# A delta-rule kernel on Trainium2: its 64 pipelined steps put into a hardware loop of three steps per turn round

## The chip, the cores and the metric

The kernel runs on one core of one Trainium2 chip. A core has five engines that run their own instruction streams: TensorE (PE, with its weight loads shown as PEld), VectorE (DVE), ScalarE (ACT), GpSimd (POOL) and SyncE (SP), which here issues the DMAs. They meet at semaphores. The metric is the device time of one execution in microseconds (us).

## The reference

A transformer block with adaptive normalisation. An input of 8 x 256 tokens x 256 channels goes through layer norm and a modulation; then attention by a gated delta rule over 32 heads (key width 48, value width 96); then a mixture of 8 experts, 2 per token. The part that this case is about is the delta rule:

```python
def step(S, inp):
    qt, kt, vt, gt, bt = inp
    S = S * jnp.exp(gt)[..., None, None]
    mem = jnp.einsum('bhk,bhkv->bhv', kt, S)
    delta = (vt - mem) * bt[..., None]
    S = S + jnp.einsum('bhk,bhv->bhkv', kt, delta)
    o = jnp.einsum('bhk,bhkv->bhv', qt * scale, S)
    return (S, o)
```

q, k and v come from projections of the normalised tokens, each followed by a causal convolution with 4 taps and a SiLU; the output is normalised, gated and projected back.

## The kernel before

Three stages follow each other, each a block with its own tiles: `prepare` (norms, decays), `delta_rule`, `experts`. Between stages all engines meet.

`delta_rule` cuts its work into 64 steps (`STEPS = NQ * B`): 8 groups q of four heads, and in each the 8 batches b; the index of a step is `it = q * B + b`. Inside a step the 256 tokens are two chunks of 128. The triangular system of each chunk is inverted by merging blocks over 7 levels (`merge1` and `merge2`, in two groups g of four 128 x 128 matrices), and the result is refined in `w0`, `residual` and `delta`.

The steps are pipelined over four turns. Each compute engine calls `turn(a, b, c, d)`: step a is projected, convolved and scored; step b, one earlier, is inverted; step c is solved and its output formed; step d is finished. A turn is 15 halves (`slots`), and the same list of pieces is walked on PE, DVE, ACT and POOL, each of which takes the pieces that it has. Tiles that live from turn to turn have NB = 3 buffers; the buffer is `m = it % NB`.

Nothing in this stage is a loop of the hardware: Python writes all 61 full turns (and three at each end) out into straight code, so that every semaphore value and every buffer address is a constant. An instruction carries one semaphore wait; where two waits stand ahead of one, the other becomes an EVENT_SEMAPHORE instruction of its own, which the sequencer of the engine executes before it reads on.

SP runs two functions: `weights(q)` waits until the projections and gates of the previous group are done (`v_ps`, `g_ps`, `v_ok`) and issues 15 DMAs; `batch(q, b)` waits until step it - 3 has let go of its buffers and issues four (`hb`, `abc`, two for `bcb`). PE's `qk_` of a step waits for the weights (`w_ld`) and for `hb` (`h_ld`).

The other two stages already have small hardware loops: `groups` (line 65) writes turn 0 out and loops over turns 1 to 3 with `eng.Fori`. There, semaphore values and addresses that depend on the turn are computed by register instructions, ALU_OP and FUSED_REGOPS, and COMPARE_BRANCH closes the loop.

```python
def groups(eng, turn):
    turn(0)
    with eng.Fori(1, GROUPS) as g:
        turn(g)
```

Of the kernel before, what the change touches and what calls it, by code (L numbers as in the profile page):

```python
# [12 lines left out]
B, T, D = 8, 256, 256  # L13
# [9 lines left out]
NQ = H // QH  # L23
# [7 lines left out]
NB = 3  # L31
# [20 lines left out]
def wait_apart(eng, sem, value, passed):  # L52

    if isinstance(value, int):
        wait(eng, sem, value)
    else:
        eng.wait_ge(sem, value)
        eng.sem_inc(passed, 1)
# [275 lines left out]
def delta_rule(nc, A, mem, scr):  # L335

    with ExitStack() as ctx:
# [67 lines left out]
        def steps(eng, turn):  # L405
            turn((0, 0), None, None, None)
            turn((1, 1), (0, 0), None, None)
            turn((2, 2), (1, 1), (0, 0), None)
            full = STEPS - 3
            for d in range(full):  # L410
                turn((d + 3, d % NB), (d + 2, (d + 2) % NB), (d + 1, (d + 1) % NB), (d, d % NB))
            d = full
            turn(None, (d + 2, (d + 2) % NB), (d + 1, (d + 1) % NB), (d, d % NB))
            turn(None, None, (d + 2, (d + 2) % NB), (d + 1, (d + 1) % NB))
            turn(None, None, None, (d + 2, (d + 2) % NB))
# [27 lines left out]
        def run(eng, on):  # L443
            steps(eng, lambda a, b, c, d: slots(a, b, c, d, on))

        def nothing(*_):
            return None
# [5 lines left out]
        @block.sync  # L453
        def _(sp):
            sp.dma_start(wo[:], A["Wo"].rearrange("(t p) n -> p t n", p=P)).then_inc(s["c_ld"], 16)
            sp.dma_start(gw[:], A["gnorm_w"]).then_inc(s["c_ld"], 16)

            sp.wait_ge(s["set_ok"], 6)

            def weights(q):  # L460
                wait_apart(sp, s["v_ps"], q * B * 2, s["passed_sp"])
                wait_apart(sp, s["g_ps"], q * B * 2, s["passed_sp"])
                wait_apart(sp, s["v_ok"], q * B * VT, s["passed_sp"])
                for k in range(KT):
                    for n, name in enumerate(("Wq", "Wk")):
                        sp.dma_start(wqk[:, k, 2 * n:2 * n + 2, :].rearrange("p a (h d) -> p (a h) d", h=2)[:, :, 0:DK],
                                     A[name][k * P:(k + 1) * P, bass.ds(q * (QH * DK), QH * DK)]
                                     .rearrange("p (h d) -> p h d", d=DK)).then_inc(s["w_ld"], 16)
                for wt, name in ((wv, "Wv"), (wg, "Wg")):
                    sp.dma_start(wt[:], A[name][:, bass.ds(q * QV, QV)].rearrange("(k p) n -> p k n", k=KT)  # L470
                                 ).then_inc(s["w_ld"], 16)
                for n, name in enumerate(("conv_q_w", "conv_k_w")):
                    for h in range(QH):
                        sp.dma_start(cw[64 * (h % 2):64 * (h % 2) + DK, 2 * n + h // 2, :],
                                     A[name][bass.ds(q * (QH * DK) + h * DK, DK), :]).then_inc(s["w_ld"], 16)
                sp.dma_start(cw[:, 2 * PAIRS:, :], A["conv_v_w"][bass.ds(q * QV, QV), :].rearrange("(t p) k -> p t k", p=P)
                             ).then_inc(s["w_ld"], 16)

            def batch(q, b):
                it = q * B + b  # L480
                m = it % NB

                if not isinstance(it, int) or it >= NB:
                    wait_apart(sp, s["g_ps"], (it - NB + 1) * 2, s["passed_sp"])
                    wait_apart(sp, s["dec_ok"], (it - NB + 1) * U, s["passed_sp"])
                    wait_apart(sp, s["kqb_ok"], (it - NB + 1) * PAIRS, s["passed_sp"])

                wait_apart(sp, s["h_ld"], it * 16, s["passed_sp"])
                wait_apart(sp, s["a_ld"], it * 16, s["passed_sp"])
                wait_apart(sp, s["b_ld"], it * 32, s["passed_sp"])  # L490
                sp.dma_start(hb[:, m], mem["hT"][:, :, bass.ts(b, T)]).then_inc(s["h_ld"], 16)
                sp.dma_start(abc[:, m], scr["a"][b, bass.ds(q * QH, QH), :].partition_broadcast(P)).then_inc(s["a_ld"], 16)
                for side in range(2):
                    src = scr["b"][b, bass.ds(q * QH, QH), :].rearrange("(a s) t -> s a t", s=2)[side]
                    sp.dma_start(bcb[64 * side:64 * side + 64, m], src.partition_broadcast(64)).then_inc(s["b_ld"], 16)

            weights(0)
            for b in range(B):
                batch(0, b)
            for q in range(1, NQ):  # L500
                weights(q)
                for b in range(B):
                    batch(q, b)
            sp.wait_ge(s["acc_ok"], STEPS * CH + 1)

# [846 lines left out]
```

## Time and profile before

| | |
|---|---|
| median of 3 runs | 2898.83 us (2896.83 to 2899.85) |
| the profiled execution | 2896.83 us, of which the span of the trace is 2895.0 us |
| busy: PE, DVE, ACT, POOL | 2585.6, 2278.5, 1761.1, 597.1 us |
| first delta-rule matmul, last accumulation of the stage | at 131.6 us and at 2471.5 us |
| one full turn | 35.74 us |
| instruction records in the trace | 61565 |

The span is the stretch between the first and the last record of the trace. Busy time leaves out register, branch, semaphore and DMA-issuing instructions; those are found by source line, with their duration, and a q behind the engine's name (PEldq, DVEq, SPq). An idle stretch is put down to whoever released it.

### The profile page before, as it was taken

The numbers are of one execution on the slowest core, as the hardware profiler recorded it, in microseconds if no ns is written. First come the engines' busy times: TensorE is split into PE (matmuls) and PEld (weight loads), VectorE is DVE, ScalarE is ACT, GpSimd is POOL, SyncE is SP. The second block draws the span as 40 slices with busy tenths as digits, with TensorE's granted clock in tenths as the row PEclk, the third lists the DMA queues.
The fourth block names the chain that finished last, engine by engine and source line by source line (L and its number), as shares of the span: only waits on it lengthen the run. The fifth ranks groups of instructions, "written<-read, shape, count | busy, mean of one in ns | idle before, by whom it ended". The sixth has DMA issues, their size and how long they took to land. (4 is left out here: it accounts for less than half of the span.)

```text
span 2895.0 us, 61565 instructions
## 1 busy us (share of the span) xinstructions
PE 2585.6 (89%) x22496; PEld 2151.4 (74%) x22496; DVE 2278.5 (79%) x5647; ACT 1761.1 (61%) x4019; POOL 597.1 (21%) x733
## 2 busy tenths in 40 slices
PE   1289999999999999999999999999999998578787
PEld 0168888888888888888888888888888887345445
DVE  3479999988999999999999999999999996143334
ACT  1157777777777777777777777777777775121111
POOL 0022222222222222222222222222222221000000
PEclk6589999999999999999999999999999999789888
DMA  2300010001000100010002000200020000200000
GB/s 89 103 27 27 14 56 27 27 14 56 27 27 14 56 27 27 14 56 30 30 8 69 27 27 1 69 27 27 2 69 27 27 2 1 89 29 0 29 29 7
DMA packets 93536, 95.26 MB, mean 33 GB/s; under 512 B 31217, under 2 KB 82106, under 8 KB 93250
## 3 DMA queue, kind: packets, MB, share of 16 engines
q1 hardware_dynamic: 93250, 91.44, 10.2%
q8 instruction: 180, 2.95, 0.4%
q14 instruction: 106, 0.87, 0.1%
HBM read 72.10 MB, written 2.54 MB: 26 GB/s over the span
## 5 line engine op out<-in xcount | busy, mean ns | idle before, releaser
L711 DVE TENSOR_TENSOR dr_w<-dr_ps,mask 128x512 bf16<-128x512 f32 x768 | 522.2, 680 | 175.8 <-PE dr_ps L521 175.7
L725 DVE SCALAR_TENSOR_TENSOR dr_y<-dr_ps,dr_cw,dr_y 128x255 f32<-128x255 f32 (+2 forms) x1344 | 573.0, 473 | 28.6 <-ACT dr_y L850 22.0
L840 ACT CAST dr_tn<-dr_ps 128x512 bf16<-128x512 f32 x640 | 375.3, 586 | 152.6 <-PE dr_ps L534 152.6
L843 ACT CAST dr_tt<-dr_ps 128x512 bf16<-128x512 f32 x768 | 460.6, 600 | 1.1 <-PE dr_ps L541 1.1
L625 PE MATMUL dr_ps<-dr_w,dr_am 128*128 128x96 f32 x3072 | 416.4, 279 | 2.5 <-ACT dr_w L902 2.5
L625 PEld LDWEIGHTS dr_ps<-dr_w,dr_am 128*128 128x128 f32 x3072 | 377.1, 192 | 10.5 <-ACT dr_w L902 3.0
L541 PE MATMUL dr_ps<-dr_tt,dr_w 128*128 128x128 bf16 x3072 | 297.8, 219 | 69.4 <-DVE dr_w L711 69.4
L521 PE MATMUL dr_ps<-dr_tn,dr_b 128*128 128x128 bf16 x3072 | 297.0, 219 | 0.0
L534 PEld LDWEIGHTS dr_ps<-dr_w,dr_tt 128*128 128x128 bf16 x2560 | 186.4, 98 | 141.3 <-issue 70.0
L547 PE MATMUL dr_ps<-dr_hb,dr_wqk 128*128 128x256 f32 x1024 | 254.6, 392 | 22.2 <-DMA dr_hb<-hT 22.2
L541 PEld LDWEIGHTS dr_ps<-dr_tt,dr_w 128*128 128x128 bf16 x3072 | 204.1, 98 | 81.2 <-DVE dr_w L711 80.5
L534 PE MATMUL dr_ps<-dr_w,dr_tt 128*128 128x128 bf16 x2560 | 249.0, 220 | 7.1 <-DVE dr_w L711 5.9
L944 POOL TENSOR_TENSOR dr_sq<-dr_qk 128x256 f32<-128x256 f32 x128 | 78.4, 613 | 716.4 <-ACT dr_qk L860 716.4
L734 DVE TENSOR_TENSOR_SCAN dr_dec<-dr_abc,const 128x128 f32<-128x128 f32 x512 | 223.6, 497 | 0.0
L547 PEld LDWEIGHTS dr_ps<-dr_hb,dr_wqk 128*128 128x128 f32 x1024 | 187.6, 193 | 43.6 <-issue 22.6
L767 DVE SCALAR_TENSOR_TENSOR dr_am<-dr_ps,dr_gam,dr_dec 128x256 f32<-128x256 f32 x512 | 216.8, 474 | 3.2 <-PE dr_ps L608 3.2
L968 POOL TENSOR_TENSOR dr_fo<-dr_vo,dr_nhalf 128x4 f32<-128x4 f32 x128 | 130.2, 1017 | 397.3 <-DVE dr_vo L805 397.3
L960 POOL TENSOR_SCALAR_AFFINE_SELECT dr_b<-dr_b 128x512 bf16<-128x512 bf16 x128 | 94.5, 738 | 546.4 <-ACT dr_b L892 546.4
L521 PEld LDWEIGHTS dr_ps<-dr_tn,dr_b 128*128 128x128 bf16 x3072 | 204.0, 98 | 0.0
L547 PE MATMUL dr_ps<-dr_hb,dr_wv 128*128 128x256 f32 x768 | 198.3, 395 | 1.0 <-DVE dr_y L725 1.0
L902 ACT COPY dr_w<-dr_ps 128x384 f32<-128x384 f32 x384 | 188.5, 491 | 9.4 <-PE dr_ps L625 9.3
L690 PE MATMUL dr_ps<-dr_wo,dr_oT 128*128 128x256 f32 x768 | 193.1, 388 | 1.0 <-ACT dr_oT L928 1.0
(187 smaller groups left out, 4729.6 us busy)
## 6 DMA issues: line engine op xcount, KB each, us to landing
dr_abc<-scr_a SPq DMA_DIRECT2D x64, 512.0 KB, 4.1
dr_hb<-hT SPq DMA_DIRECT2D x64, 256.0 KB, 2.5
dr_bcb<-scr_b SPq DMA_DIRECT2D x128, 64.0 KB, 3.3
ex_modb<-scr_mod SPq DMA_DIRECT2D x4, 1024.0 KB, 6.6
dr_wo<-in_Wo SPq DMA_DIRECT2D x1, 3072.0 KB, 11.2
dr_wv<-in_Wv SPq DMA_DIRECT2D x8, 384.0 KB, 4.0
dr_wg<-in_Wg SPq DMA_DIRECT2D x8, 384.0 KB, 4.0
p_x<-in_x SPq DMA_DIRECT2D x4, 512.0 KB, 6.8
```

Source lines behind the costliest of these rows:

```text
L521: last = pe.matmul(ps[:, (X0, X1)[g], (u % QH) * P:(u % QH + 1) * P], b16[:, m, u, :], id16[:] if l == 0 else tn[:, u, :], start=True, sto ...
L534: last = pe.matmul(ps[:, (X2, X1)[g], (u % QH) * P:(u % QH + 1) * P], tt[:, u, :], w16[:, u, :], start=True, stop=True)
L541: last = pe.matmul(ps[:, (X0, X2)[g], (u % QH) * P:(u % QH + 1) * P], wt[:, u, :], id16[:] if l == 0 else tt[:, u, :], start=True, stop=True)
L547: last = pe.matmul(ps[:, bank, off:off + T], wt(k), hb[:, m, k, :], start=(k == 0), stop=(k == KT - 1))
L625: last = pe.matmul(ps[:, bank, h * DV:(h + 1) * DV], wt(h), x[:, h * DV:(h + 1) * DV], start=(start and h == 0), stop=(h == QH - 1), skip_ ...
L690: last = pe.matmul(ps[:, CO, 0:D], oT[:, t, :], wo[:, (it // B) * VT + t, :], start=(t == 0), stop=(t == VT - 1))
L711: v.tensor_tensor((tn if l == 0 else w16)[:, us, :], ps[:, (X0, X1)[g], :].rearrange("p (u n) -> p u n", u=QH), bc(mask[:, l, :], 1, QH), ...
L725: v.scalar_tensor_tensor(y[:, slot, x:T], ps[:, (A0, A1)[n % 2], off:off + T - x], cw[:, t, TAPS - 1 - x:TAPS - x], y[:, slot, x:T], ALU.m ...
L734: v.tensor_tensor_scan(dec[:, u, :], abc[:, m, h, c * P:(c + 1) * P], ident, 0.0, ALU.mult, ALU.add).then_inc(s["dec_ok"], 1)
L767: ins = v.scalar_tensor_tensor(am[:, m, u], ps[:, (A0, A1)[side], a * 2 * P:(a + 1) * 2 * P].rearrange("p (n t) -> p n t", n=2), gam[:, m, ...
L840: act.copy(tn[:, us, :], ps[:, (X2, X1)[g], :].rearrange("p (u n) -> p u n", u=QH)).then_inc(s["tn_ok"], 1)
L843: act.copy(dst, ps[:, (X0, X2)[g], :].rearrange("p (u n) -> p u n", u=QH)).then_inc(s["tt_ok"], 1)
```

## The change

The 61 full turns become a loop over 20 rounds of three turns (so that the buffer of a step is still a constant within the round), and one turn behind it. This holds for PE, DVE, ACT and POOL, since all four go through `steps`. On SP the loop over groups and the loop over batches inside it become hardware loops. No work on data is added or taken away.

```diff
             full = STEPS - 3
-            for d in range(full):
+            loops = full // NB
+            with eng.Fori(0, loops) as i:
+                for m in range(NB):
+                    d = i * NB + m
+                    turn((d + 3, m), (d + 2, (m + 2) % NB), (d + 1, (m + 1) % NB), (d, m))
+            for d in range(loops * NB, full):
                 turn((d + 3, d % NB), (d + 2, (d + 2) % NB), (d + 1, (d + 1) % NB), (d, d % NB))
...
             for b in range(B):
                 batch(0, b)
-            for q in range(1, NQ):
+            with sp.Fori(1, NQ) as q:
                 weights(q)
-                for b in range(B):
+                with sp.Fori(0, B) as b:
                     batch(q, b)
```

## Rows read from the trace of the kernel before

**Rows 1.** The page, the whole span in 40 slices: busy tenths, PE's granted clock

```profile
PE   1289999999999999999999999999999998578787
DVE  3479999988999999999999999999999996143334
PEclk6589999999999999999999999999999999789888
```

**Rows 2.** Busy time by stretch: us, PE, PEld, DVE, ACT, POOL (x instructions), clock, DMA, GB/s

```profile
443.62:479.37 35.75, 34.53 (x337) 30.23 (x336) 32.40 (x81) 26.02 (x60) 9.05 (x11) 1.00 0.09 27
2590.00:2689.00 99.00, 82.53 (x260) 48.87 (x260) 36.52 (x98) 19.10 (x33) 2.40 (x3) 0.88 0.07 22
```

**Rows 3.** Waits from 700 to 2300 us: waiter, releaser: us in total, times, longest

```profile
DVE dr_w L711 <- PE dr_ps L521: 115.3, 134, 1.7
...
PE dr_ps L541 <- DVE dr_w L711: 47.2, 44, 1.1
```

**Rows 4.** The DMA queues from 700 to 1700 us: packets, MB, share of time

```profile
q8 instruction: 77, 1.26, 0.5%
q14 instruction: 45, 0.37, 0.1%
```

**Rows 5.** The DMA queues from 2690 to 2790 us, inside the loop of `experts`, all of them

```profile
q1 hardware_dynamic: 1328, 2.10, 6.3%
```

**Rows 6.** Line 65 (`Fori` of `groups`): ns min/median/max, first and last start

```profile
L65 DVEq COMPARE_BRANCH  x6: 50/60/80, 57.9 to 2890.4; - x6
...
L65 PEldq COMPARE_BRANCH  x6: 76/214/226, 59.2 to 2884.7; - x6
```

**Rows 7.** Line 474, DMAs of under 1 KB: us from issue to landing

```profile
DMA to landing us min/median/max: 1.6/2.5/3.9
```

**Rows 8.** Timeline round the start of a turn: start, us, engine, line, op

```profile
696.48 0.50 PE L620 MATMUL dr_ps<-const,dr_vT 128*128 128x128 f32 x3
...
697.21 1.96 PE L547 MATMUL dr_ps<-dr_hb,dr_wqk 128*128 128x256 f32 x8
697.56 0.54 DVE L776 TENSOR_TENSOR dr_rhs<-dr_ps,dr_nrm 128x384 f32<-128x384 f32 x1
...
698.02 0.68 DVE L711 TENSOR_TENSOR dr_tn<-dr_ps,mask 128x512 bf16<-128x512 f32 x1
...
699.01 0.39 PE L541 MATMUL dr_ps<-id,dr_tn 128*128 128x128 bf16 x4
```

**Rows 9.** One turn (1200 to 1235.74 us): semaphore instructions of lines 49 and 519

```profile
L49 DVEq EVENT_SEMAPHORE  x14: 21/21/21, 1202.0 to 1234.2; - x14
L49 PEldq EVENT_SEMAPHORE  x10: 51/51/51, 1202.7 to 1233.5; - x10
L519 PEldq EVENT_SEMAPHORE  x10: 51/51/51, 1206.4 to 1230.6; - x10
```

**Rows 10.** Register instructions of the loop of `experts`, by line, on DVE and PE

```profile
L1208 DVEq ALU_OP  x15: 40/40/45, 2602.7 to 2817.1; - x15
L1209 DVEq FUSED_REGOPS  x18: 46/46/53, 2601.0 to 2819.6; - x18
L1209 DVEq EVENT_SEMAPHORE  x6: 21/21/21, 2503.6 to 2520.9; - x6
L1205 DVEq FUSED_REGOPS  x12: 69/72/82, 2592.5 to 2793.0; - x12
L1070 PEldq FUSED_REGOPS  x6: 37/44/52, 2588.6 to 2828.8; - x6
```

**Rows 11.** Timeline of PEld in `experts`: turn 0 (straight), then turn 1 (loop)

```profile
2497.51 0.50 PEld L1087 LDWEIGHTS ex_ps<-ex_fT,ex_W 128*128 128x128 f32 x2 [1.18 <-ACT ex_fT L1171]
...
2521.74 2.02 PEld L1095 LDWEIGHTS ex_ps<-ex_W,ex_gT 128*128 128x128 f32 x10 [1.72 <-DVE ex_gT L1210]
...
2596.55 0.50 PEld L1087 LDWEIGHTS ex_ps<-ex_fT,ex_W 128*128 128x128 f32 x2 [1.18 <-ACT ex_fT L1171]
...
2620.69 2.02 PEld L1095 LDWEIGHTS ex_ps<-ex_W,ex_gT 128*128 128x128 f32 x10 [1.65 <-DVE ex_gT L1210]
```

**Rows 12.** Timeline from 1200 us: a hand-over from DVE to PE

```profile
1205.70 0.66 DVE L711 TENSOR_TENSOR dr_w<-dr_ps,mask 128x512 bf16<-128x512 f32 x1
...
1206.41 0.31 PEld L534 LDWEIGHTS dr_ps<-dr_w,dr_tt 128*128 128x128 bf16 x4
```

**Rows 13.** The page's costliest groups: line, engine, op, x count | busy us, mean ns

```profile
L534 PE MATMUL dr_ps<-dr_w,dr_tt 128*128 128x128 bf16 x2560 | 249.0, 220 | 7.1 <-DVE dr_w L711 5.9
```

**Rows 14.** Timeline of SP's queue at the change of a group, and landing of `dr_hb`

```profile
684.74 0.39 SPq L466 DMA_DIRECT2D dr_wqk<-in_Wq  x1
...
692.87 0.63 SPq L491 DMA_DIRECT2D dr_hb<-hT  x1
```

**Rows 15.** The same for tile `dr_hb` from 684 to 700 us

```profile
DMA to landing us min/median/max: 2.5/2.5/2.5
```

**Rows 16.** Timeline of SP's queue in `experts`, turn 0 (straight) and turn 2 (loop)

```profile
2485.86 0.47 SPq L1056 DMA_DIRECT2D ex_modb<-scr_mod  x1
2486.38 0.47 SPq L1058 DMA_DIRECT2D ex_xg<-in_x  x1
...
2691.69 0.38 SPq L1056 DMA_DIRECT2D ex_modb<-scr_mod  x1
2692.27 0.38 SPq L1058 DMA_DIRECT2D ex_xg<-in_x  x1
```

## The prediction

> **What bounds the kernel now.** I read the page's 40 slices first. From the fourth to the thirty-third slice PE shows 9 tenths and the granted clock 9 [rows 1]: this is the delta rule, and PE is its bound. The table by stretch says how tightly: in one turn of 35.75 us PE is busy 34.53 us, DVE 32.40, ACT 26.02 and POOL 9.05, at a clock of 1.00 [rows 2]. The reader is to see that PE has 1.2 us of idle per turn and DVE 3.3 us, so that whatever makes both late by a microsecond has nowhere to go. The waits say where the idle time lies: between 700 and 2300 us PE waits 44 times for DVE's last mask of a turn, 47.2 us in all, and DVE waits 134 times for PE, 115.3 us in all [rows 3]. 1600 us are 44.8 turns of 35.74 us, so that is once a turn (1.07 us) and three times a turn (0.86 us each). The two engines hand work to each other all the time, and often just in time: DVE ends a mask at 1205.70 + 0.66 = 1206.36 and PE loads it at 1206.41 [rows 12].
>
> So I look at what the change puts in front of instructions: the branch that closes a round, register instructions ahead of the waits, and a slower SP.
>
> **The branch back.** Of 20 rounds, 19 end in a taken branch, on each compute engine. Where the loop's code stays in the engine's buffer the price is that of the loops in the other stages: COMPARE_BRANCH took at most 226 ns on PE and 80 ns on DVE [rows 6], and from 2690 to 2790 us, inside such a loop, the queues list no instruction fetch at all [rows 5]. By that, 19 x 0.226 = 4.3 us if nothing hid it. The Trainium skill, "Advanced Engine Details and Errata", Control Flow Timing, gives about 108 ns for a compare-and-branch; 19 of those would be 2.1 us, and the trace's PE is twice as slow and its DVE faster.
>
> But is this loop of that kind? In 1000 us of straight delta rule (28 turns of 35.74 us) PE's fetch queue moved 77 packets, 1.26 MB: 16.4 KB each, 2.75 packets a turn, so three turns are 8.3 packets or 135 KB. The other engines' queue moved 45 packets, 0.37 MB, 13 KB a turn, 40 KB for three [rows 4]. A turn of `experts` has 260 matmuls and 260 loads on PE against 337 and 336 [rows 2], so its body is 0.77 of a delta turn, about 35 KB. The loop shown to need no fetch is a quarter of the new one, and register instructions are still to be added. Whether 135 KB are still there when the branch goes back, the trace can't show; I take it that they are not. The Trainium skill, "Runtime: NRT & Kernel Launch", Instruction fetch mechanics, says that instruction memory is a FIFO of 32 KiB for most engines and 128 KiB for PE, refilled in order, and that a taken branch to a target outside the current window stops until the target has been fetched; by that rule PE and DVE miss at each of the 19 branches, and the change is a loss.
>
> The price of a miss is one fetch. The nearest rows are small DMAs: 1.6, 2.5 or 3.9 us from issue to landing [rows 7]. With PE's branch of 0.2 us the median gives 2.7 us. Part of it is covered. On DVE, the last instruction of a turn (L776) waits for PE's transposes, done at 696.48 + 0.50 = 696.98; the sequencer can be past it and at the branch about then, and the next turn's first instruction (L711) starts at 698.02 [rows 8]: cover 1.0 us. PE needs that mask at 699.01, when DVE has had it since 698.70: another 0.3 us. So 2.7 - 1.0 - 0.3 = 1.4 us are exposed; PE's own fetch runs beside it and has a cover of the same kind (its transposes L620 wait for nothing late, and eight matmuls of 0.24 us follow at 697.21). I take 1.5 us a round: 19 x 1.5 = 28 us. Ends: 4 us (nothing is fetched) and 19 x (3.9 + 0.2) = 78 us (slowest landing, no cover).
>
> **Register instructions.** A value that depends on the round must be computed: ALU_OP or FUSED_REGOPS, 40 to 72 ns on DVE, 37 to 52 ns on PE [rows 10]. I count in the code about 101 waits a turn on PE and 85 on DVE. Most should cost nothing: in `experts` PE went from its first load of line 1087 to that of line 1095 in 24.23 us in the straight turn and in 24.14 us in the loop, register instructions and all [rows 11]. The cover is what an engine still has queued, here 34.5 and 32.4 us of work a turn. It is gone where the sequencer stands in a separate wait and the engine runs dry. Such waits are 14 a turn on DVE (21 ns) and 20 on PE (51 ns) [rows 9]. In the loop of `experts` line 1209 has 6 EVENT_SEMAPHORE in turn 0 and none later, but FUSED_REGOPS [rows 10]: the register instruction carries the wait. So on PE 44 ns take the place of 51 and nothing is added; on DVE 46 to 72 ns take the place of 21, some 40 ns more, 14 times a turn. Since PE picks up DVE's masks within 0.05 us [rows 12] I count half of them: 7 x 0.04 = 0.28 us a turn, 60 turns: 17 us. Ends: 0 (DVE's 3.3 us of idle take it), and PE starved in its densest part, the merges (four matmuls in 0.39 us [rows 8], one alone 0.22 [rows 13], so 57 ns for each further one): 51 of its waits x 44 ns = 2.2 us a turn, 135 us.
>
> **SP.** The buffers of a batch are asked for three steps ahead, so a slower SP hides there. At the seven changes of group it can't: the weights may not be overwritten before the last gate, so the first DMA goes out at 684.74, `hb` behind the 15 weight DMAs at 692.87 [rows 14], and lands 2.5 us later, at 695.4 [rows 15]; PE's `qk_` starts at 697.21 [rows 8]. Cover: 1.8 us. With registers, the gap between two DMAs is 2692.27 - 2692.07 = 0.20 us, in straight code 0.05 us [rows 16]: 0.15 more, x 16 = 2.4 us, and some 0.3 us for the waits and the loop. 2.7 - 1.8 = 0.9 us, x 7 = 6 us. Ends: 0, and twice the price per DMA: (5.1 - 1.8) x 7 = 23 us. Queued behind a late `hb` on PE is everything of the turn, and DVE and ACT wait for PE.
>
> **Sum.** 28 + 17 + 6 = 51 us on the profiled execution: 2896.83 + 51 = 2948 us. The median of the runs is 2.0 us above that execution, so 2950 us.
>
> **Rivals.**
> *PE starves (+120 us and more).* PE is 97% busy, so its sequencer may have little in hand; then 2.2 us a turn and the branches make 2.2 x 60 + 28 + 6 = 166 us, 3065 us. For it: hand-overs within 0.05 us. Against: between the merges lie fp32 matmuls, eight in 1.96 us [rows 8], in which the sequencer can gain, and the loop of `experts` lost nothing. It decides if register instructions ahead of a group take longer than the group before it.
> *Nothing to see (within 6 us).* The branch stays in the buffer and the sequencers run ahead: 4.3 us at most, hidden behind what is queued. For it: the small loop fetches nothing [rows 5]. Against: the 135 KB.
> *Faster.* PE's 20 separate waits a turn become register instructions of 44 ns for 51: 20 x 7 ns x 60 = 8 us less, 2891 us. It needs PE's waits to be the only exposed thing, DVE's 40 ns hidden and no fetch at the branch; it is lost once a branch costs 0.45 us.
>
> **How the numbers follow.** The forecast's case (+15 to +120 us) gets 0.62, PE starving 0.16, nothing to see 0.10, a small loss of 6 to 15 us 0.06, faster 0.06. The predicted time is that of the first, 2950 us. Its own range is 2914 to 3019. The range of 8 in 10 leaves out faster, half of nothing to see and the far end of starving: 2899 to 3070. 0.2% (6 us) is about what a measurement of this kernel can tell from no change: faster 0.06, same 0.10, slower 0.84.
>
> **What would show it.** In the profile after: fetch packets between 700 and 1700 us about as many as before (a resident loop would show none); COMPARE_BRANCH 19 times, and behind it, every third turn, an idle stretch of about 1.5 us on DVE or PE that is missing in the two turns between; turns without the branch longer by 0.3 us; a DMA wait in front of L547 seven times. Wrong if all three turns of a round are longer by a microsecond or more (starvation), if every third turn is late by more than 3 us, or if they are all 35.74 us.

## The result: 3083 us, slower by 6.4%, and the profile after

| | before | after |
|---|---|---|
| median (range) | 2899.34 us (2896.83 to 2900.23, 4 runs) | 3083.47 us (3077.23 to 3088.94, 4 runs) |
| span of the profiled execution | 2895.0 us | 3086.7 us |
| busy: PE, DVE, ACT, POOL | 2585.6, 2278.5, 1761.1, 597.1 us | 2650.6, 2285.6, 1761.1, 591.9 us |

The ratio of after to before is 1.0637, 95% interval 1.062 to 1.0653: 184 us more. The forecast of 2950 us and its range up to 3070 us both missed it. PE is 65 us *busier*, though it has the same matmuls; that is the first hint that not all of the loss is waiting.

The page of after answers [rows 1]: PE's slices fall from 9 tenths to 8 or 9 in turn over the whole stage.

```profile
PE   1389899999898898898898898898898899587887
PEclk6699999999999999999999999999999999798888
```

To see how the loss is spread I take the time from the first matmul of L552 in one turn to that in the next (L547 before). Before, these are 35.74 or 35.75 us in all but three of 62 turns, and 35.97 at most. After, they repeat in threes. Over the 19 rounds that end in a taken branch the means are 43.32 us for the turn with the branch (42.12 to 44.45), 38.00 us for the one behind it and 35.77 us (median) for the third. So a round costs 7.57 + 2.25 = 9.8 us more, 19 rounds 187 us, and that is the loss (from the first of these matmuls to the last, 62 turns, it takes 2404.6 us against 2216.4; the profiled executions differ by 192 us, the medians by 184). The first line below is a third turn of a round, with the columns of [rows 2]; the others are pieces of 2 us round a branch:

```profile
1207.55:1243.32 35.77, 34.55 (x338) 30.17 (x336) 32.48 (x82) 26.00 (x61) 8.97 (x12) 1.00 0.09 28
1278.00:1280.00 2.00, 0.73 (x7) 0.50 (x7) 1.95 (x6) 1.05 (x3) 1.02 (x1) 1.00 0.06 12
1280.00:1282.00 2.00, 0.00 (x0) 0.00 (x0) 0.00 (x0) 0.18 (x1) 1.23 (x2) 0.65 0.00 0
1282.00:1284.00 2.00, 0.77 (x6) 0.56 (x6) 0.92 (x3) 0.00 (x0) 0.00 (x0) 0.50 0.05 12
1284.00:1286.00 2.00, 0.64 (x3) 0.43 (x4) 0.67 (x3) 0.29 (x1) 0.00 (x0) 0.50 0.00 0
1286.00:1288.00 2.00, 2.00 (x6) 1.55 (x6) 0.00 (x0) 0.19 (x1) 0.00 (x0) 0.50 0.00 0
1288.00:1290.00 2.00, 2.00 (x11) 1.54 (x10) 0.00 (x0) 0.40 (x2) 0.00 (x0) 0.50 0.04 8
1290.00:1292.00 2.00, 2.00 (x20) 1.99 (x18) 1.09 (x2) 0.99 (x4) 0.00 (x0) 0.79 0.00 0
```

The reader is to see two things. The third turn is what a turn was before, register instructions and all. Behind the branch PE does nothing in a whole piece of 2 us, then works at a granted clock of 0.50, that is at 1.2 instead of 2.4 GHz, until 1290 us.

The line of the loop (L411) shows what the branch takes, on each engine (columns as in [rows 6], whose PE branch took 214 ns):

```profile
L411 PEldq COMPARE_BRANCH  x20: 79/4648/5784, 340.6 to 2566.3; - x20
...
L411 DVEq COMPARE_BRANCH  x20: 55/63/80, 341.3 to 2566.9; - x20
```

The middle of the three durations is the median: 4.65 us on PE, 63 ns on DVE, and 45 ns on ACT and on POOL. The shortest on PE, 79 ns, is the 20th branch, which is not taken. By these records PE alone stops, but DVE stops too. The same line from 1270 to 1290 us, one branch, has for each engine the branch and behind it the first register instruction of the new round:

```profile
L411 PEldq COMPARE_BRANCH  x1: 3702/3702/3702, 1278.3 to 1278.3; - x1
...
L411 DVEq COMPARE_BRANCH  x1: 63/63/63, 1279.0 to 1279.0; - x1
...
L411 ACTq COMPARE_BRANCH  x1: 45/45/45, 1279.6 to 1279.6; - x1
L411 ACTq FUSED_REGOPS  x1: 68/68/68, 1279.9 to 1279.9; - x1
...
L411 POOLq COMPARE_BRANCH  x1: 45/45/45, 1280.5 to 1280.5; - x1
L411 POOLq FUSED_REGOPS  x1: 50/50/50, 1280.7 to 1280.7; - x1
L411 DVEq FUSED_REGOPS  x1: 98/98/98, 1281.9 to 1281.9; - x1
L411 PEldq FUSED_REGOPS  x1: 68/68/68, 1282.1 to 1282.1; - x1
```

ACT and POOL go on 0.3 and 0.2 us after their branch. DVE goes on 2.9 us after it (2.8 to 4.5 us over the 19 branches): its stop lies *behind* the record of the branch, PE's inside it. The timeline of the same place (columns as in [rows 8], idle time and its releaser in brackets):

```profile
1278.36 0.50 PE L625 MATMUL dr_ps<-const,dr_vT 128*128 128x128 f32 x3
...
1282.35 0.60 PE L526 MATMUL dr_ps<-id,dr_b 128*128 128x128 bf16 x4 [3.49 <-issue]
...
1282.75 0.37 PE L630 MATMUL dr_ps<-dr_rhs,dr_tf 128*128 128x96 bf16 x2
...
1285.33 0.34 PE L630 MATMUL dr_ps<-dr_rhs,dr_tf 128*128 128x96 bf16 x2 [2.22 <-issue]
...
1285.70 3.78 PE L552 MATMUL dr_ps<-dr_hb,dr_wqk 128*128 128x256 f32 x8
...
1290.13 1.43 PE L630 MATMUL dr_ps<-dr_w,dr_am 128*128 128x96 f32 x8
...
1291.40 0.49 PE L688 MATMUL dr_ps<-const,dr_og 128*128 128x128 f32 x3
```

and the same instructions one turn earlier, where no branch is:

```profile
1242.59 0.50 PE L625 MATMUL dr_ps<-const,dr_vT 128*128 128x128 f32 x3
...
1242.93 0.39 PE L526 MATMUL dr_ps<-id,dr_b 128*128 128x128 bf16 x4
...
1243.32 1.96 PE L552 MATMUL dr_ps<-dr_hb,dr_wqk 128*128 128x256 f32 x8
...
1246.50 0.49 PE L688 MATMUL dr_ps<-const,dr_og 128*128 128x128 f32 x3
```

Start against start, the loss of this round divides up with nothing left over. From L625 to L526: 3.99 us instead of 0.34, 3.65 more, the branch of 3.70 us with no cover at all. From L526 to L552: 3.35 instead of 0.39, 2.96 more, of which 2.22 is a *second* stop in the middle of four matmuls of L630, six matmuls behind the head of the loop, and 0.74 the slow clock and small gaps. From L552 to L688: 5.70 instead of 3.18, 2.52 more, matmuls at the low clock (the eight of L552 3.78 us for 1.96, those of L630 1.43 for 1.08, when the clock was coming back). Sum 9.13 us; the two turns took 42.38 and 38.28 us, 9.12 more than twice 35.77. This branch was a short one (3.70 us, the median 4.65), which is why this round is below the mean of 9.8 us. The clock's part, 0.74 + 2.52 = 3.3 us a branch, also accounts for PE's 65 us more of busy time, 3.4 us for each of 19 branches.

The waits over the same 1600 us as [rows 3] say the same. 1600 us hold 13.7 rounds of 117 us, and the two stops are there once a round:

```profile
DVE dr_tn L716 <- PE dr_ps L526: 130.5, 29, 6.4
...
PE dr_ps L526 <- issue: 57.5, 13, 5.6
...
PE dr_ps L546 <- DVE dr_w L716: 47.7, 41, 1.2
...
PE dr_ps L630 <- issue: 30.2, 13, 2.9
```

DVE's wait at L716 for PE in the tile `dr_tn` is new (29 times, before once). PE's wait for DVE (47.2 us before) hardly changed, 1.16 us each time for 1.07: the hand-overs within a turn hardly suffered.

PE's fetch queue from 700 to 1700 us, against 77 packets in [rows 4]:

```profile
q8 instruction: 93, 1.52, 0.7%
```

At 35.75 us a turn 1000 us held 28.0 turns, now 25.6, which at 2.75 packets a turn are 70. So 23 packets in 8.5 rounds are extra, 2.7 a round: the loop fetches its whole code in each round, and more. What the rest of it is, experiments 7 and 8 show.

### The profile page after: what moved, and what is told of

Same layout as the page of the kernel before. It is cut to its first block and busy times, and to the rows that moved or that the text cites. A ratio compares the mean times of both kernels' runs of the same rounds, so it can differ in the third digit from the quotient of the medians.

```text
span 3086.7 us, 71844 instructions
## 1 busy us (share of the span) xinstructions
PE 2650.6 (86%) x22496; PEld 2187.0 (71%) x22496; DVE 2285.6 (74%) x5647; ACT 1761.1 (57%) x4019; POOL 591.9 (19%) x733
## 5 line engine op out<-in xcount | busy, mean ns | idle before, releaser
L716 DVE TENSOR_TENSOR dr_w<-dr_ps,mask 128x512 bf16<-128x512 f32 x768 | 523.2, 681 | 170.5 <-PE dr_ps L526 167.6
L630 PE MATMUL dr_ps<-dr_w,dr_am 128*128 128x96 f32 x3072 | 421.9, 281 | 2.5 <-ACT dr_w L907 2.5
L630 PEld LDWEIGHTS dr_ps<-dr_w,dr_am 128*128 128x128 f32 x3072 | 382.8, 194 | 11.0 <-ACT dr_w L907 3.0
L552 PE MATMUL dr_ps<-dr_hb,dr_wqk 128*128 128x256 f32 x1024 | 287.7, 430 | 23.7 <-DMA dr_hb<-hT 22.7
L526 PE MATMUL dr_ps<-dr_tn,dr_b 128*128 128x128 bf16 x3072 | 297.1, 219 | 0.0
L552 PEld LDWEIGHTS dr_ps<-dr_hb,dr_wqk 128*128 128x128 f32 x1024 | 207.4, 213 | 56.6 <-issue 27.6
L716 DVE TENSOR_TENSOR dr_tn<-dr_ps,mask 128x512 bf16<-128x512 f32 x128 | 88.1, 688 | 188.3 <-PE dr_ps L526 185.7
L855 ACT ACTIVATE dr_y<-dr_ps,dr_cw 128x256 f32<-128x256 f32 x256 | 107.2, 470 | 173.5 <-PE dr_ps L552 173.5
L526 PEld LDWEIGHTS dr_ps<-dr_tn,dr_b 128*128 128x128 bf16 x3072 | 203.9, 98 | 0.0
L552 PE MATMUL dr_ps<-dr_hb,dr_wv 128*128 128x256 f32 x768 | 198.3, 395 | 1.2 <-DVE dr_y L730 1.2
```

Source lines behind the costliest of these rows:

```text
L526: last = pe.matmul(ps[:, (X0, X1)[g], (u % QH) * P:(u % QH + 1) * P], b16[:, m, u, :], id16[:] if l == 0 else tn[:, u, :], start=True, sto ...
L552: last = pe.matmul(ps[:, bank, off:off + T], wt(k), hb[:, m, k, :], start=(k == 0), stop=(k == KT - 1))
L630: last = pe.matmul(ps[:, bank, h * DV:(h + 1) * DV], wt(h), x[:, h * DV:(h + 1) * DV], start=(start and h == 0), stop=(h == QH - 1), skip_ ...
L716: v.tensor_tensor((tn if l == 0 else w16)[:, us, :], ps[:, (X0, X1)[g], :].rearrange("p (u n) -> p u n", u=QH), bc(mask[:, l, :], 1, QH), ...
```

## The experiments

All times below are medians; the kernel before ran beside each group of experiments, and ratios are to it (2899.65 us for experiments 1, 4, 7 and 8, 2898.3 for 2, 3, 5 and 6, 2899.41 for 9 to 12). In all of them SP's loops stay rolled.

**1. Which engine's branch? PE straight, the others in the loop.**

```diff
-            with eng.Fori(0, loops) as i:
-                for m in range(NB):
-                    ...
+            if eng is not nc.tensor:
+                with eng.Fori(0, loops) as i:
+                    for m in range(NB):
+                        ...
+            else:
+                for d in range(loops * NB):
+                    turn((d + 3, d % NB), (d + 2, (d + 2) % NB), (d + 1, (d + 1) % NB), (d, d % NB))
```

> PE's 61 full turns are straight code again; DVE, ACT, POOL and SP keep their loops. Theory A, PE alone pays: its COMPARE_BRANCH took 4648 ns in the median after the change, those of DVE, ACT and POOL 63, 45 and 45 ns. Then this runs in 2894 to 2908 us, no engine has a branch of over 0.1 us and every turn takes 35.8 us. Rival B, the other engines' code is fetched too and only hides behind PE's stall: 19 times 1 to 3 us stay, 2920 to 2955 us. Rival C, register instructions ahead of the waits of DVE and ACT: every turn longer by 0.3 us or more, from 2918 us.

Measured: 2949.88 us, ratio 1.0178 (1.0161 to 1.0195), 50 us over before. With PE out of the loop, 134 us of the 184 are gone, but not all: another engine's branch has a price of its own. The loop's line from 1108 to 1116 us (here L412) and the timeline behind it show whose:

```profile
L412 DVEq COMPARE_BRANCH  x1: 63/63/63, 1110.2 to 1110.2; - x1
...
L412 DVEq FUSED_REGOPS  x1: 98/98/98, 1113.8 to 1113.8; - x1
```

```profile
1110.29 1.96 PE L556 MATMUL dr_ps<-dr_hb,dr_wqk 128*128 128x256 f32 x8
...
1113.99 0.69 DVE L720 TENSOR_TENSOR dr_tn<-dr_ps,mask 128x512 bf16<-128x512 f32 x1 [2.81 <-issue]
...
1114.74 0.40 PE L550 MATMUL dr_ps<-id,dr_tn 128*128 128x128 bf16 x4 [2.50 <-DVE dr_tn L720]
```

DVE's sequencer stops for 3.6 us (1110.2 to 1113.8), DVE is idle for 2.8, and PE waits 2.5 us for the mask. The turn with the branch takes 38.34 us in the mean, the others 35.77: 2.6 x 19 = 49 us.

**2. DVE alone in the loop** (condition `eng is nc.vector`).

> DVE alone runs the loop; PE, ACT and POOL keep straight code (SP's loops stay rolled). If the 50 us of the kernel with PE straight (2949.9 us) are DVE's branch, this gives 2944 to 2953 us, and behind each of DVE's 19 branches its next register instruction starts 2.8 to 3.8 us late. If they come from ACT's or POOL's loop or from SP's, it gives under 2930 us.

Measured: 2949.2 us, ratio 1.0172 (1.0156 to 1.0187). The same 50 us without ACT and POOL: they are DVE's. Turn with the branch 38.45 us, 2.7 x 19 = 51 us.

**3. ACT and POOL alone in the loop** (condition `eng in (nc.scalar, nc.gpsimd)`).

> ACT and POOL alone run the loop (SP's loops stay rolled); PE and DVE are straight. If ACT's and POOL's rounds are small enough to be there when the branch goes back (their next register instruction came 0.2 to 0.3 us behind the branch), this takes as long as the kernel before, 2896 to 2904 us. If each taken branch costs its engine a fetch whatever the size of the body, ACT, which hands rows to PE in every turn, makes it 2920 us or more.

Measured: 2901.02 us, ratio 1.0007 (0.9998 to 1.0016): nothing that can be told from no change. The turns with a branch take 35.76 us. The other engines' fetch queue from 700 to 1700 us falls from 45 packets [rows 4] to 23:

```profile
q14 instruction: 23, 0.19, 0.1%
```

So the rounds of ACT and POOL are not fetched anew. With SP's loops alone rolled (experiment 5) it moved 43, so 20 packets of 8.2 KB in 28 turns, 5.9 KB a turn, are the code of the two together. The 23 packets that stay are then DVE's in straight code, some 20 KB for three turns.

**4. PE alone in the loop** (condition `eng is nc.tensor`).

> Only PE's full turns are a loop; DVE, ACT and POOL are straight again, SP keeps its loops. Theory A: all of the loss stays, 3075 to 3095 us, with 19 branches of some 4.6 us on PE. Rival B (stalls of several engines in a row): 3000 to 3060 us. Rival C: the part of the loss that is PE's register instructions; turns without a branch would be longer than 35.8 us.

Measured: 3083.0 us, ratio 1.0639 (1.0621 to 1.0657): all of the loss. PE's 184 and DVE's 50 us don't add, since both stop at the same branch and DVE is back first (1281.9 against 1282.1 us above). The smaller stall is covered by the larger.

**5. SP alone.** The compute engines straight, only SP's two loops rolled.

> Only SP's loops over groups and batches are rolled, the compute engines are straight. My prediction counted 6 us for it (0 to 23). The trace of the changed kernel shows no DMA wait in front of L552 at the changes of group, so I now expect 0: 2896 to 2903 us. If SP's registers do cost, it is over 2905 us.

Measured: 2900.67 us, ratio 1.0003 (0.9994 to 1.0012). SP's loops cost nothing that can be told from no change.

**6. Is it a price of the branch or of the loop? Six turns in a round.** 10 rounds, 9 taken branches, as many turns from the loop (60).

```diff
-            loops = full // NB
+            loops = full // (2 * NB)
             with eng.Fori(0, loops) as i:
-                for m in range(NB):
-                    d = i * NB + m
+                for k in range(2 * NB):
+                    d, m = i * (2 * NB) + k, k % NB
                     turn((d + 3, m), (d + 2, (m + 2) % NB), (d + 1, (m + 1) % NB), (d, m))
-            for d in range(loops * NB, full):
+            for d in range(loops * 2 * NB, full):
```

> The whole change with six turns in a round instead of three: 10 rounds, 9 taken branches. If the loss is a price per taken branch (9.9 us each), it is 9 x 9.9 = 89 us: 2980 to 2995 us. If it were a price of the loop's code volume or of the turns (fetching, register instructions), it would stay near 3083 us, since as many turns run from the loop; if a branch over twice the distance cost twice as much, also.

Measured: 2988.66 us, ratio 1.0313 (1.0297 to 1.0329), 90.4 us over before: 10.0 us for each of 9 branches. The loss goes with the number of taken branches, not with the code run from the loop nor with the distance of the branch:

```profile
L411 PEldq COMPARE_BRANCH  x10: 79/4150/4923, 445.8 to 2460.9; - x10
```

**7. The second stop: the loop's first instruction at the start of a block.** The builder can place the head of a loop in a chosen slot of a block, the piece of code that is fetched at a time.

```diff
-            with eng.Fori(0, loops) as i:
+            with nc.Fori(0, loops, engines=OrderedEngineSet([eng.engine]), head_slot={eng.engine: 0}) as i:
```

> The changed kernel with the first instruction of each engine's loop placed at the start of a fetch block of 256 instructions. Theory A with two fetches: the first stop is the block that holds the head, the second, 2.2 us six matmuls later, the next block, since the head lies near the end of its block. With the head at a block's start the first stop stays at 4.6 us, the second is gone or hidden, and the clock has less to lose: 2.2 us and some of the 2 to 3 us of slow matmuls, 19 times, so 3000 to 3045 us. Rival: the second stop has another cause (a late operand), 3075 to 3090 us.

Measured: 3028.28 us, ratio 1.0443 (1.0423 to 1.0463), 55 us less than the change. In the waits from 700 to 2300 us the first stop is still there, and no wait for issue at L631 (L630 of after) is listed any more:

```profile
PE dr_ps L527 <- issue: 62.0, 14, 5.2
```

Timeline behind a branch:

```profile
1256.71 0.60 PE L527 MATMUL dr_ps<-id,dr_b 128*128 128x128 bf16 x4 [3.54 <-issue]
1257.11 0.53 PE L631 MATMUL dr_ps<-dr_rhs,dr_tf 128*128 128x96 bf16 x4
1257.43 2.76 PE L553 MATMUL dr_ps<-dr_hb,dr_wqk 128*128 128x256 f32 x6
```

So the second stop hung on where the head lies in its block: moved to the start of one, the loop has it no more. The four matmuls of L631 run through, and L553 starts 0.72 us behind L527 instead of 3.35. PE's fetch queue over the whole execution, after and in this run:

```profile
q8 instruction: 233, 3.82, 0.5%
...
q8 instruction: 214, 3.51, 0.5%
```

These are 19 packets fewer, one for each taken branch. A round costs 6.6 us (means 40.59 and 37.48) instead of 9.8: 3.2 less, of which the stop is 2.2.
```diff
-            with eng.Fori(0, loops) as i:
+            with nc.Fori(0, loops, engines=OrderedEngineSet([eng.engine]), hint_back_edge=True) as i:
```

> The changed kernel with a prefetch hint at the head of each round that names the branch at its end (one BRANCH_PREFETCH_HINT per round and engine). Theory A: PE's branch waits because the code at its target is asked for only when the branch is taken. With the hint it falls from 4.6 us to under 0.5 us; if the second stop of 2.2 us, six matmuls behind the head, goes too, 2900 to 2912 us; if it stays, with its part of the clock's loss, 2940 to 2990 us. If the branch's time is not a fetch, 3083 us as before.

Measured: 2919.86 us, ratio 1.007 (1.0053 to 1.0087), between the two ranges expected: 164 of the 184 us are back. The branch is cheap again, and so are the pieces around it:

```profile
L412 PEldq BRANCH_PREFETCH_HINT  x20: 31/36/50, 231.1 to 2287.1; - x20
...
L412 PEldq COMPARE_BRANCH  x20: 88/357/385, 340.0 to 2394.5; - x20
```

Apart from the hint the program is the changed kernel; the stops are gone, and so are packets. PE's fetch queue over the whole execution:

```profile
q8 instruction: 196, 3.21, 0.5%
```

That is 37 fewer than the 233 without the hint, two for each of 19 branches (with six turns in a round, 196 against 213, again two for each of 9). It is still 16 more than the 180 of the straight code, so PE's loop does not stay in its buffer: the code is fetched in every round, but the head is asked for in time. With the slot's one packet and one stop (experiment 7), this shows that the loss was the fetch behind the branch.

**9. Hint and head at slot 0 together.**

> The whole change with the prefetch hint ahead of the branch and the loop's first instruction at slot 0 of its block. The hint alone left 0.56 us in the turn with the branch (36.32 for 35.76 us) and 20 us in all. If what is left is a second fetch behind the head, as without the hint, this gives about 2905 us and all turns 35.76 us. If it is the taken branch itself (0.36 us on PE) and its pieces, it stays at 2915 to 2922 us.

Measured: 2916.07 us, ratio 1.0059 (1.0045 to 1.0073), within the interval of the hint alone. The turn with the branch stays at 36.3 us, so what the hint leaves is not a second stop.

**10. Hint with six turns in a round.**

> The prefetch hint, with six turns in a round: 9 taken branches. If the 20 us that the hint leaves are a price per branch (1.1 us each), it is 10 us: 2907 to 2912 us. If they are a price of running from the loop at all, it stays at 2918 us or more.

Measured: 2909.16 us, ratio 1.0033 (1.0021 to 1.0045): 9.8 us over before, half of the hint's 20. What is left goes with the branches as well, as far as the noise lets one say.

**11 and 12. Hint on PE alone (the others straight), and hint on the others alone (PE straight).**

> PE alone runs the loop, with the prefetch hint; DVE, ACT and POOL are straight (SP's loops stay rolled). Against 3083.0 us for the same without the hint. If what the hint leaves is PE's, it gives 2914 to 2921 us as in the kernel with the hint on all engines; if DVE's, 2900 to 2906 us.

> The mirror of the one before: PE straight; DVE, ACT and POOL in the loop with the prefetch hint. Against 2949.9 us for the same without the hint. If the hint hides DVE's fetch as it hid PE's and the rest was PE's, it takes as long as the kernel before: 2897 to 2904 us. If DVE keeps a part of its stall, it is 2910 to 2921 us.

Measured: PE alone 2913.71 us, ratio 1.005 (1.0036 to 1.0064); the others alone 2901.72 us, ratio 1.0008 (0.9999 to 1.0017). So 14 of the 20 us are PE's: its turn with the branch takes 36.33 us, 0.58 more, 11 us in 19 rounds, most of it the branch of 0.36 us. DVE's stall is gone: its next instruction starts 0.2 us behind the branch. In the kernel with PE straight and the hint on the others, the queues from 700 to 1700 us list no fetch but PE's:

```profile
q1 hardware_dynamic: 31430, 30.61, 10.1%
q8 instruction: 77, 1.26, 0.5%
```

That is worth a second look. With the hint DVE fetches nothing in these 1000 us, so its buffer seems to hold the round of three turns; without the hint it stopped at each branch (3.6 us at the one above), and fetched (with DVE alone in the loop the other engines' queue moved 64 packets in these 1000 us, against 45 before). A round of six turns is not held: with the hint the other engines' queue moved 64 packets.

No version was faster than the kernel before. Two loops cost nothing that can be measured: ACT and POOL as they are, and DVE, ACT and POOL with the hint.

## Why the prediction was wrong

The direction was right, at 0.84; the size was not: 51 us were forecast and 184 came, beyond the range.

**The branch back** is the step that failed, as the term of the sum that was mis-sized: 28 us forecast, 187 measured, beyond its own upper end of 78. That PE's branch must fetch its target was taken rightly. For DVE it was taken from a size that was not DVE's: the 40 KB for three turns are those of DVE, ACT and POOL together, and DVE's part is some 20 KB (experiment 3). DVE stopped all the same. The Trainium skill, "Runtime: NRT & Kernel Launch", Instruction fetch mechanics, has a taken branch outside the window wait until its target is fetched. Experiments 4 and 8 agree for PE (4.65 us at the branch, 0.36 with the hint). DVE's stop of 3.6 us in experiment 1 looks the same, but its round of 20 KB is below the 32 KiB that the prediction took from there, and with the hint nothing was fetched; why it stopped is not shown. The prediction's error was to say "the price of a miss is one fetch" and to take for it the median of small DMAs, 2.5 us [rows 7]. Four things were wrong in it, and the loss is PE's in all four:
- One miss took 4.65 us on PE (3.5 to 5.8), and DVE's stop 2.8 to 4.5 us in the changed kernel; the slowest small DMA was 3.9.
- The cover of 1.3 us was worked out for DVE. PE has none: its branch stands directly behind the transposes (L625, L620 before), and the stop of 3.70 us moved the next matmul by 3.65. The prediction gave PE "a cover of the same kind" without a row for PE's sequencer; it was 0.
- A second fetch, 2.2 us, followed six matmuls later. The same section of the skill gives blocks of 16 KiB as the unit of a refill, and the 16.4 KB a packet of PE's queue in [rows 4] are in line with that (the other engines' packets are of 8.2 KB). A head near the end of a block would need a second one at once. Where the head lay was not read, but with it at a block's start experiment 7 had no second stop and one packet fewer at each branch.
- The clock. Here PE stopped for 3.5 us and came back at 0.50 of its clock, and the matmuls up to 1291.4 us took 3.3 us more (0.74 + 2.52 above). The prediction had no term for it, though a slower clock was there to be seen wherever PE had been idle (the first slices of [rows 1], 5 to 6 tenths, and 0.88 in `experts` [rows 2]).

By the measured sizes the sum would have been 19 x (4.65 + 2.2 + 3.3) = 193 us, near the 187 measured.

For DVE alone the term was nearer: 1.4 us exposed were forecast, 2.6 were measured (3.6 us of stop for 2.7). It is hidden behind PE's stall, as experiment 4 shows. The low price that "Advanced Engine Details and Errata", Control Flow Timing, of the Trainium skill gives for a compare-and-branch, about 108 ns, holds for none of PE's taken branches here: 4648 ns without and 357 ns with the hint. DVE's, ACT's and POOL's records are below it (63, 45 and 45 ns), and DVE's leaves out its stop.

**Register instructions**: 17 us forecast, nothing measured. The third turn of a round takes 35.77 us against 35.74, 1 to 2 us in all, and its busy times are near those of [rows 2]. In one such turn DVE has 7 waits by a separate semaphore instruction at line 49 and 7 ALU_OPs there, for 14 of the first before [rows 9] (on PE 8 of the 10 stay, where the prediction put register instructions in their place):

```profile
L49 DVEq ALU_OP  x7: 40/40/40, 1207.6 to 1238.9; - x7
L49 DVEq EVENT_SEMAPHORE  x7: 21/21/21, 1208.5 to 1240.9; - x7
```

The lower end, 0, was the right one; the hand-overs within 0.05 us [rows 12] did not mean that the sequencer was at its limit. The rival in which PE starves falls with it: its time (3065 us) is near what was measured, but for another reason; the third turn of a round would have been long as well.

**SP**: 6 us forecast, nothing measured where SP's loops were the only change (experiment 5). At a change of group its first DMA goes out at 409.66 and `hb` at 419.25, 9.6 us later; over the seven changes these are 9.45 to 9.97 us, against 7.57 to 8.43 before. So the loop cost 1.8 us in the mean where 2.7 were forecast, and the cover of 1.8 us was just enough:

```profile
409.66 0.41 SPq L471 DMA_DIRECT2D dr_wqk<-in_Wq  x1
...
419.25 0.71 SPq L496 DMA_DIRECT2D dr_hb<-hT  x1
```

It is not always enough. In the kernel with the hint one change of group took 10.9 us, and PE waited for `hb`; the eight matmuls behind it took 3.64 us instead of 1.96:

```profile
1279.19 3.64 PE L553 MATMUL dr_ps<-dr_hb,dr_wqk 128*128 128x256 f32 x8 [1.36 <-DMA dr_hb<-hT]
```

The signs that the prediction named came out so: fetch packets "about as many as before": more, 93; 19 branches with an idle stretch of 1.5 us: the stretch is there, at 3.5 and 2.2 us; longer turns between: not there; seven DMA waits: not there in the changed kernel, one of 1.4 us with the hint. Its own condition for being wrong, "if every third turn is late by more than 3 us", is what happened (7.6 us).

What stays open: 6 us of what the hint leaves when all four engines are in the loop (20, of which PE accounts for 14), of which the profiled execution shows 3.8 in the two turns round that late `hb`; and why DVE fetched at the branch without the hint a round that its buffer seems to hold.

## What to carry to other kernels

Before a long body goes into a hardware loop, ask for each engine how large a round is (the fetch packets of a stretch give its size), and don't take a small one for safe: DVE's 20 KB stopped at each branch. Price a stop on the bounding engine by three terms: the fetch, with no cover unless a row shows one, a second fetch if the head is not at the start of its block, and the matmuls at the low clock behind the stop. The loss here was a price per taken branch: fewer and longer rounds, straight code on the bounding engine alone, or a prefetch hint take it away, here 94, 134 and 164 of 184 us. A branch whose record lasts 63 ns is no proof that nothing stopped; look at when the next instruction of that engine's sequencer starts.

## What the runs showed of the hardware

- PE's miss lies inside the record of its branch (4648 ns), DVE's behind it (63 ns, and 2.8 to 4.5 us until its next register instruction in the changed kernel).
- Round a stop of 3.5 us and a second one of 2.2 us, PE's granted clock went from 1.00 to 0.65 in the piece of 2 us in which PE did nothing and to 0.50 in the four after it; it was back at 1.00 14 us after the branch began:

```profile
1292.00:1294.00 2.00, 2.00 (x19) 1.77 (x16) 2.00 (x6) 1.67 (x5) 0.00 (x0) 1.00 0.00 0
```

- BRANCH_PREFETCH_HINT costs 31 to 50 ns in PE's queue and took the taken branch from 4648 to 357 ns in the median. With it PE's queue moved 37 packets fewer, two for each taken branch. On DVE it also stopped all fetching inside the loop of three turns, not in that of six.
- The place of a loop's head in its block is worth 55 us here (3083 against 3028 us), with not one instruction of the data's work changed, and one fetch packet for each taken branch (233 against 214).
